# Products of six tiles on VectorE, one product buffer on GpSimd, wide loads before the next park, gathers and GpSimd products redistributed

## The diff under test

Layers 1 and 2 are cut into groups of 6, 6 and 4 tiles instead of four groups of 4. VectorE takes the groups of 6, GpSimd the last 4. In layer 2 of parts 4 and 8 (`PLAIN`) the groups stay at four tiles and VectorE makes all of them; in layer 2 of parts 12, 13 and 14 (`LATE`) GpSimd makes the last two groups of four. VectorE's product buffers go from 5 of 4 tiles to 4 of 6; GpSimd has 1 instead of 2. SyncE issues the wide loads of a part before the park and the base load of the next part. The 104 gathers that follow the first three parts are spread by a list over the iterations, where each iteration made 8.

```diff
-GROUPS = {0: [(0, 4), (4, 5)], 1: [(0, 4), (4, 8), (8, 12), (12, 16)], 2: [(0, 4), (4, 8), (8, 12), (12, 16)]}
-WIDE_SLOTS, ZSLOTS, OWN_SLOTS, Y_BANKS = 3, 5, 2, 3
+GROUPS = {0: [(0, 4), (4, 5)], 1: [(0, 6), (6, 12), (12, 16)]}
+WIDTH = 6
+WIDE_SLOTS, ZSLOTS, OWN_SLOTS, Y_BANKS = 3, 4, 1, 3
+
+PLAIN, LATE = (4, 8), (12, 13, 14)
+
 GATHER_AHEAD = 3
+GATHERS = [10, 7, 7, 7, 7, 10, 7, 7, 7, 10, 7, 7, 7, 4, 0, 0, 0]
...
+def groups(layer, part):
+
+    if layer == 2 and (part in PLAIN or part in LATE):
+        return [(0, 4), (4, 8), (8, 12), (12, 16)]
+    return GROUPS[min(layer, 1)]
...
 def on_pool(layer, part, g):
-    return layer > 0 and g == 3
+    begin = groups(layer, part)[g][0]
+    if layer == 1:
+        return begin == 12
+    if layer == 2:
+        return (begin == 12 and part not in PLAIN) or (begin == 8 and part in LATE)
+    return False
...
+def last_reader(part, g):
+
+    return next((2, part, n) for n, (a, b) in enumerate(groups(2, part)) if a <= 4 * g + 3 < b)
...
-        z = sb("z", [P, ZSLOTS, 4, PW])
+        z = sb("z", [P, ZSLOTS, WIDTH, PW])
...
-                        former = (2, part - WIDE_SLOTS, g)
+                        former = last_reader(part - WIDE_SLOTS, g)
...
             park(0)
+            load_base(0)
             for part in range(PARTS):
-                load_base(part)
-                if part < WIDE_SLOTS:
-                    load_wide(part)
+                load_wide(part)
                 if part + 1 < PARTS:
                     park(part + 1)
-                if part >= WIDE_SLOTS:
-                    load_wide(part)
+                    load_base(part + 1)
...
             def multiply(layer, part, g):
+                a, b = groups(layer, part)[g]
                 n = POOL_PRODUCTS.index((layer, part, g))
                 if n >= OWN_SLOTS:
                     pool.wait_ge(z_used, consumed(POOL_PRODUCTS[n - OWN_SLOTS]))
-                pool.wait_ge(wide_in[part % WIDE_SLOTS][g], 16 * (part // WIDE_SLOTS + 1))
+                pool.wait_ge(wide_in[part % WIDE_SLOTS][a // 4], 16 * (part // WIDE_SLOTS + 1))
...
-            for part in range(GATHER_AHEAD):
-                gather(part, 0, S)
+            gather(0, GATHER_AHEAD * S)
             for it in range(PARTS + 1):
+                first = GATHER_AHEAD * S + sum(GATHERS[:it])
                 for product in POOL_PRODUCTS:
                     if product[:2] == (1, it):
                         multiply(*product)
-                if it + GATHER_AHEAD < PARTS:
-                    gather(it + GATHER_AHEAD, 0, S // 2)
+                gather(first, first + GATHERS[it] // 2)
                 for product in POOL_PRODUCTS:
                     if product[:2] == (2, it - 1):
                         multiply(*product)
-                if it + GATHER_AHEAD < PARTS:
-                    gather(it + GATHER_AHEAD, S // 2, S)
+                gather(first + GATHERS[it] // 2, first + GATHERS[it])
...
-                    dve.wait_ge(wide_in[part % WIDE_SLOTS][g], 16 * (part // WIDE_SLOTS + 1))
+                    for quarter in range(a // 4, (b - 1) // 4 + 1):
+                        dve.wait_ge(wide_in[part % WIDE_SLOTS][quarter], 16 * (part // WIDE_SLOTS + 1))
                     one = [ps_x0[:], ps_x1[:], ps_x2[:, part % 2]][layer]
-                    nc.vector.tensor_tensor(z[:, n % ZSLOTS], one.unsqueeze(1).broadcast_to([P, 4, PW]),
+                    nc.vector.tensor_tensor(z[:, n % ZSLOTS, 0:b - a], one.unsqueeze(1).broadcast_to([P, b - a, PW]),
                                             wide[part % WIDE_SLOTS][:, a:b, :], ALU.mult).then_inc(z_vector, 1)
```

More of the change, by code:

```diff
@@ L48 @@
 STAGES = list(stages())
-PRODUCTS = [(layer, part, g) for layer, part in STAGES for g in range(len(GROUPS[layer]))]
+PRODUCTS = [(layer, part, g) for layer, part in STAGES for g in range(len(groups(layer, part)))]
 def on_pool(layer, part, g):
-    return layer > 0 and g == 3
+    begin = groups(layer, part)[g][0]
[4 more added lines that the diff above has]
+    return False
 def is_last(layer, part, g):
@@ L209, in _, with gather @@
             pool.wait_ge(idx_ready, 1)
-            def gather(part, first, last):
-                for s in range(part * S + first, part * S + last):
+            def gather(first, last):
+                for n in range(first, last):
                     nc.gpsimd.indirect_dma_start(
-                        x0[:, s * D:(s + 1) * D], None, ins["tables"],
-                        bass.IndirectOffsetOnAxis(ap=idx[:, s:s + 1], axis=0)).then_inc(rows_in[part], 16)
+                        x0[:, n * D:(n + 1) * D], None, ins["tables"],
+                        bass.IndirectOffsetOnAxis(ap=idx[:, n:n + 1], axis=0)).then_inc(rows_in[n // S], 16)
             def multiply(layer, part, g):
+                a, b = groups(layer, part)[g]
                 n = POOL_PRODUCTS.index((layer, part, g))
@@ L228, in multiply @@
                 nc.gpsimd.tensor_tensor(z_own[:, n % OWN_SLOTS], one[:].unsqueeze(1).broadcast_to([P, 4, PW]),
-                                        wide[part % WIDE_SLOTS][:, 4 * g:4 * g + 4, :], ALU.mult).then_inc(z_pool, 1)
-            for part in range(GATHER_AHEAD):
-                gather(part, 0, S)
+                                        wide[part % WIDE_SLOTS][:, a:b, :], ALU.mult).then_inc(z_pool, 1)
+            gather(0, GATHER_AHEAD * S)
             for it in range(PARTS + 1):
+                first = GATHER_AHEAD * S + sum(GATHERS[:it])
                 for product in POOL_PRODUCTS:
@@ L263, in _ @@
             for layer, part in STAGES:
-                for g, (a, b) in enumerate(GROUPS[layer]):
+                for g, (a, b) in enumerate(groups(layer, part)):
                     product = (layer, part, g)
@@ L336, in _ @@
                 bank = n % Y_BANKS
-                act.wait_ge(z_used, consumed((layer, part, len(GROUPS[layer]) - 1)))
+                act.wait_ge(z_used, consumed((layer, part, len(groups(layer, part)) - 1)))
                 if layer == 0:
@@ L424, in _ @@
                     pe.wait_ge(w12_in, 16)
-                total = GROUPS[layer][-1][1]
-                for g, (a, b) in enumerate(GROUPS[layer]):
+                total = groups(layer, part)[-1][1]
+                for g, (a, b) in enumerate(groups(layer, part)):
                     product = (layer, part, g)
```

## The program it belongs to

```python
e = jnp.stack([tbl_f[ids[:, f]] for f in range(32)], axis=1)   # x0: b, m=32, d=16
for W in (W0, W1, W2):                                         # (32, 32, 64), (32, 64, 64), (32, 64, 64)
    xk = relu(einsum('bmd,bhd,mhk->bkd', x0, xk, W))
    outs.append(sum(xk, axis=2))
h = concatenate([concatenate(outs, axis=1), dense_ctx], axis=1)
h = maximum(h @ W_top1 + b_top1, 0)
h = maximum(h @ W_top2 + b_top2, 0)
y = h @ W_top3
```

## Where the time went without the edit

| | before |
|---|---|
| median of 3 runs | 354.68 us |
| profiled execution, its own time | 355.09 us |
| span of its trace | 353.3 us |
| granted clock of TensorE, mean | 0.99 |
| TensorE busy | 292.7 us (83%) |
| VectorE busy | 279.5 us (79%) |
| GpSimd busy | 268.7 us (76%) |
| ScalarE busy | 149.4 us (42%) |
| bytes moved by DMA | 77.30 MB, mean 219 GB/s |

### Its profile

How to read it: one execution, slowest core, us unless ns; L and a number is a source line. 1 busy time by engine, 2 the same in 40 slices (tenths; PEclk the granted TensorE clock), 3 DMA queues, 4 the chain that set the end, 5 groups by cost and what they waited for, 6 DMA issues and landing times.

```text
span 353.3 us, 6193 instructions
## 1 busy us (share of the span) xinstructions
PE 292.7 (83%) x2512; PEld 185.2 (52%) x2512; DVE 279.5 (79%) x161; ACT 149.4 (42%) x397; POOL 268.7 (76%) x165
## 2 busy tenths in 40 slices
PE   0005839987998999999999899999998899999985
PEld 0002626654555566665555456666564566665654
DVE  0013929969899898979997989799997979799950
ACT  1003180818163544618181817436363529162412
POOL 4776858898989888888888989898888881808510
PEclk9999987999999999999999999999999999999999
DMA  7386969267583929294947658393919399600000
GB/s 219 79 316 236 384 199 397 87 233 296 182 347 121 400 65 411 69 360 168 350 178 272 256 195 334 109 408 105 407 50 391 123 336 405 258 2 1 2 0 2
DMA packets 21808, 77.30 MB, mean 219 GB/s; under 512 B 4146, under 2 KB 11186, under 8 KB 13459
## 3 DMA queue, kind: packets, MB, share of 16 engines
q1 hardware_dynamic: 16018, 73.47, 54.1%
q0 software_dynamic: 4096, 1.06, 2.6%
q10 hardware_dynamic: 1664, 2.36, 2.2%
HBM read 74.78 MB, written 2.10 MB: 218 GB/s over the span
## 4 chain that ended last, share of the span: by engine, by line
PE 37%; DVE 36%; ACT 7%; issue 7%; DMA 6%; POOL 6%; SPq 0%; DVEq 0%; POOLq 0%
PE ps_y L440 34%; DVE z L286 33%; POOL x L213 4%; DMA wide<-x_rows 3%; ACT ps_x L318 3%; PE ps_mlp L399 2%; ACT x_copy L318 2%; POOL z_own L228 2%; DVE pooled L259 2%; DVE pooled L253 2%; ACT hid L330 1%; DMA x<-in_tables_dram,idx 1%; DMA ids<-in_ids_dram 1%; PE ps_mlp L404 1%; ACT both L318 1%
## 5 line engine op out<-in xcount | busy, mean ns | idle before, releaser
L286 DVE TENSOR_TENSOR z<-ps_x,wide 128x2048 f32<-128x2048 f32 x112 | 251.1, 2281 | 48.8 <-DMA wide<-x_rows 35.7
L440 PE MATMUL ps_y<-z,w 128*64 128x256 f32 x1792 | 213.9, 389 | 52.9 <-DVE z L286 52.7
L440 PEld LDWEIGHTS ps_y<-z,w 128*64 128x64 f32 x1792 | 129.2, 139 | 130.6 <-issue 55.1
L228 POOL TENSOR_TENSOR z_own<-x_copy,wide 128x2048 f32<-128x2048 f32 x32 | 146.0, 4565 | 29.8 <-ACT x_copy L318 27.9
L213 POOL DMA_INDIRECT x<-in_tables_dram,idx x128 | 122.2, 954 | 35.3 <-issue 33.5
L318 ACT ACTIVATE ps_x<-ps_y 64x256 f32<-64x256 f32 x128 | 45.7, 357 | 119.1 <-PE ps_y L440 116.4
L440 PE MATMUL ps_y<-z_own,w 128*64 128x256 f32 x512 | 60.7, 379 | 0.0
L318 ACT ACTIVATE x_copy<-ps_y 64x256 f32<-64x256 f32 x128 | 48.4, 378 | 3.1
L440 PEld LDWEIGHTS ps_y<-z_own,w 128*64 128x64 f32 x512 | 37.0, 137 | 18.3
L318 ACT ACTIVATE x<-ps_y 64x256 f32<-64x256 f32 x32 | 12.1, 379 | 52.9 <-PE ps_y L440 52.5
L318 ACT ACTIVATE both<-ps_y 64x256 f32<-64x256 f32 x64 | 24.2, 378 | 1.5
(11 more groups left out here) (12 smaller groups left out, 18.1 us busy)
## 6 DMA issues: line engine op xcount, KB each, us to landing
wide<-x_rows SPq DMA_DIRECT2D x64, 1024.0 KB, 7.9
base<-x_rows SPq DMA_DIRECT2D x16, 256.0 KB, 11.7
x<-in_tables_dram,idx POOLq DMA_INDIRECT x128, 4.0
x_rows<-x SPq DMA_DIRECT2D x16, 128.0 KB, 1.8
w<-in_w_dram ACTq DMA_DIRECT2D x1, 1024.0 KB, 7.8
top<-in_W_top_dram ACTq DMA_DIRECT2D x1, 512.0 KB, 7.8
top1a<-in_W_top_dram ACTq DMA_DIRECT2D x1, 256.0 KB, 6.4
w<-in_w_pairs_dram ACTq DMA_DIRECT2D x1, 160.0 KB, 2.6
```

What stands on the lines that cost most here:

```text
L228: nc.gpsimd.tensor_tensor(z_own[:, n % OWN_SLOTS], one[:].unsqueeze(1).broadcast_to([P, 4, PW]), wide[part % WIDE_SLOTS][:, 4 * g:4 * g + ...
L286: nc.vector.tensor_tensor(z[:, n % ZSLOTS], one.unsqueeze(1).broadcast_to([P, 4, PW]), wide[part % WIDE_SLOTS][:, a:b, :], ALU.mult).then_ ...
L440: mm = nc.tensor.matmul(ps_y[K * c:K * c + K, bank, 0:HALF], weights, moving[:, c * HALF:(c + 1) * HALF], start=t == 0, stop=t == total - 1)
```

## On the chip

The kernel now needs 5.1% more time.

The changed kernel takes 372.64 us (median of 4 runs, 371.55 to 375.59) against 355.1 us for the kernel before in the same comparison. The ratio is 1.0506, with a 95% interval of 1.0434 to 1.0577: slower by 17.5 us. The profiled execution took 371.55 us, its span is 369.7 us.

The account below looks back on a forecast made before the run. GpSimd was taken to bound the steady stretch, VectorE and TensorE to set the pace after the change: 354.7 - 12 + 13.7 = 356.4 us, a little less for small TensorE gaps, so 356.0 us, range 349.5 to 361.5.

Parts of the forecast that it names:

- GpSimd bounds the steady stretch by its gathers: Steady stretch: GpSimd's cycle of two products and eight gathers, 18.94 us, has no slack; seven gathers need about 17.7 us.
- The stretch gives back 12 us: Steady stretch up to layer 2 of part 12: iterations go from 19.13 to 18.1 us, 12 us over some 12 iterations.
- the extra VectorE products of parts 4 and 8: Layer 2 of parts 4 and 8: they fall where the MLP already makes VectorE wait; no cost was counted.
- Three idle waits of 4.57 us, 13.7 us together: Layer 2 of parts 12, 13, 14: TensorE idles about 4.57 us each time for GpSimd's second product, costing about 13.7 us.
- It is the buffer, not GpSimd's speed: Layer 2 of parts 12 to 14: one buffer, so GpSimd's second product waits for TensorE's 1.90 us of matmuls on the first.
- Six-tile products count as nothing: Products of six tiles save VectorE a few tenths of an iteration's microseconds, lengthen TensorE's first wait of a stage; counted as nothing.

## Looking back

### Why the prediction was wrong

The main cause of the measured outcome: in layer 2 of parts 12, 13 and 14 GpSimd makes two products in a row through one buffer, and TensorE, which goes in order, stands still while the second is made. Without these late products, and with the rest of the change kept, the kernel took 348.63 us: they account for 24.0 of the 372.64 us. The prediction saw this mechanism, priced it at 13.7 us, set 12 us of gain against it and said 356 us. The step that failed is the price, three idle waits and nothing behind them: 13.7 us forecast, 24.0 measured. The gain, forecast at 12 us, measured 7.0.

- **GpSimd bounds the steady stretch by its gathers.** Right. With the new order of SyncE's queue alone the kernel took 351.16 us: VectorE's waits for the wide loads went away in the stretch, and the pace came to 18.94 us an iteration (19.13 before), the length of GpSimd's cycle of two products and eight gathers. With seven gathers that cycle is 17.7 us, as forecast, and no longer sets the pace.
- **The stretch gives back 12 us.** Too much. Two of four iterations came to 17.4 us (17.50 forecast), but the one with the MLP, which is run after each four parts, took 20.97 us instead of 20.06, and the one behind it 18.31. In these VectorE waits 1.34 and 0.94 us for TensorE to free a buffer. The mean is 18.51 us, not 18.1, and TensorE began layer 2 of part 12 8.4 us earlier than before (288.89 against 297.31 us). Without the late products 7.0 us of this lead are left at the end. The prediction let the extra VectorE products of parts 4 and 8 fall into waits of VectorE; in the iteration of part 4 it was busy 19.57 of 20.97 us, against 17.43 of 20.06 in an iteration with the MLP before. Whether they made it longer was not tried.
- **Three idle waits of 4.57 us, 13.7 us together.** The waits were 4.64, 4.66 and 4.65 us: 13.95. But TensorE lost 24.8 us from layer 2 of part 12 to the end of the span (80.8 against 56.0). The rest is what the waits set off, and the prediction had no term for it:
  - The clock. The granted clock fell from 1.00 to 0.50 (2.4 to 1.2 GHz) inside the waits. The matmuls behind them held TensorE 3.62, 3.47 and 3.21 us, where the same work takes 1.83, 1.73 and 1.73 at full speed in the run without the late products: 5.0 us. The groups that follow in the first two stages add about 1.4 (0.94, 5.63 and 5.97 us, against 0.53, 5.23 and 5.39). That is 6.4 us. The Trainium skill, "TensorE: Matmul & The Clock Gate", section "What's actually happening", describes the two levels and says that the slow one is the default, which activity releases. The clock of 0.50 right behind each of the three waits agrees.
  - The gathers. The last two stood behind the second product of part 12, which had itself waited 8.00 us for TensorE; so the rows of part 15 were written to DRAM and read back as `wide` late, VectorE waited 6.52 us for `wide`, and TensorE 2.8 us for VectorE. Of these 2.8 us, 1.6 are there without the late products too (VectorE waits 3.02 us): the list that spreads the gathers puts the last ones later than before, which the prediction did not look at.
  - A third product in a row: in part 14 the first of the two late products had itself to wait until TensorE had read layer 1's product from the one buffer, and TensorE waited 1.24 us for it.
  - Together 13.95 + 6.4 + 2.8 + 1.2 = 24.4 us, of which 0.65 replaces a gap that the kernel before had. About 1.1 of the 24.8 us stays unassigned.
- **It is the buffer, not GpSimd's speed.** Argued in the prediction, shown by two runs on the kernel before: with the late products and two buffers it takes 354.54 us (no difference that can be measured from 355.59), with one buffer 388.95. The trace with one buffer (of an execution of 393.81 us) also shows 16.1 us lost ahead of part 12's layer 2, because there GpSimd, still with eight gathers, stops for TensorE. From layer 2 of part 12 on, TensorE needs 78.6 us with one buffer and 55.8 with two. The Trainium skill, "Perfetto Trace Analysis", section "Optimization Strategy", says that the same gap repeating on the engine that should be busy can mean too few buffers for the next tile; the trace agrees, with three gaps of 4.65 us.
- **Six-tile products count as nothing.** Not separated. A product of six tiles took 3.35 us and one of four 2.28, so twelve tiles cost VectorE 6.7 instead of 6.8 us, which fits. They are in the run of 348.63 us, which as a whole is 7.0 us faster than before; what they alone cost or give is not shown.
- **The range.** 349.5 to 361.5 us would have held a stall that stayed a stall: 355.1 - 8.4 + 13.95 = 360.7 us with the lead and the waits as measured. It had no room for what follows a stall on a nearly saturated engine.

### What to carry to other kernels

Moving work to a less busy engine can lose time if two pieces in a row go through one buffer to an engine whose program takes them in order: here each second piece, 4.5 us of work, cost TensorE an idle wait of 4.65 us. Ask of every buffer count whether two producers' turns follow each other anywhere, also in a special case near the end. An idle wait on TensorE is to be priced with the slow matmuls that came behind it here (6.4 us on 13.95), and with the transfers whose issue stands behind the waiting instruction in another engine's queue.

### What the runs showed that was not expected

Each wait of 4.65 us on a TensorE that had been at full clock cost about 2 us more in slow matmuls on average (6.4 us for three). A gather that costs GpSimd 1.2 us hardly shows in the chain of waits when its lateness arrives as a DMA wait elsewhere: in the kernel before that chain put 6% on GpSimd, whose cycle of 18.94 us nevertheless bounded the iteration of 19.13.
